# Sliding-window attention on one Trainium2 core: each mask product cut into four quarters of the TensorE array

### What is the reference?

```python
H, hd, W = (NHEAD, HEAD_DIM, WINDOW)          # 16 heads of 8, a window of 64 keys
q = (x @ Wq.T).reshape(B, S, H, hd).transpose(0, 2, 1, 3)   # k, v alike; B = 2, S = 1024
key_idx = qpos[:, None] + offsets[None, :]    # the last 64 keys, own one included
valid = (key_idx >= 0) & (key_idx < S)
scores = jnp.einsum('bhsd,bhswd->bhsw', q, kw) / hd ** 0.5
scores = jnp.where(valid[None, None, :, :], scores, -jnp.inf)
attn = jax.nn.softmax(scores, axis=-1)
out = jnp.einsum('bhsw,bhswd->bhsd', attn, vw)
```

### Which lines change?

Each mask product becomes four matmuls, one for each quarter of the array, in the order of the score matmuls. A quarter's weights are the 64 x 64 identity at its rows, and what streams are 64 rows of the mask. The masks are laid out anew, so that 64 rows serve both halves: `m0` is needed only for the upper half of the queries of the first M step of a stack, and `wT` (256 wide) replaces `w0T` and the unused `w1T`; its half starts at column 64 or 0. The constants keep their size.

```diff
 CONSTB = [("identb", 128), ("ustrict", 128), ("onesb", 128), 
-          ("w0T", 128), ("w1T", 128), ("m0", 128), ("m1", 128)]
+          ("wT", 256), ("m0", 128), ("m1", 128)]
...
         banks = k.pair(2 * self.wait_slot(w, "max", n))
-        for h in range(2):
-            if dd == 0:
-                mask = k.cbw("m0", 256).unsqueeze(1).to_broadcast([128, 2, 256])
-            else:
-                mask = k.cb("m1").unsqueeze(1).to_broadcast([128, 4, 128])
-            e.matmul(banks[:, h, :], k.cb("identb"), mask, start=True, stop=False, skip_group_check=True)
+        for half in range(2):
+            for h in range(2):
+                r = slice(64 * h, 64 * h + 64)
+                if dd == 0 and half == 0:
+                    mask = k.cbw("m0", 256)[r].unsqueeze(1).to_broadcast([64, 2, 256])
+                else:
+                    mask = k.cb("m1")[r].unsqueeze(1).to_broadcast([64, 4, 128])
+                e.matmul(banks[64 * half:64 * half + 64, h, :], k.cb("identb")[r, r], mask, start=True, stop=False, skip_group_check=True)
...
-        for h in range(2):
-            e.matmul(banks[:, h, :, 0:n], k.cb("identb"), k.cbw("w0T", n).unsqueeze(1).to_broadcast([128, 2, n]),
-                     start=True, stop=False, skip_group_check=True)
+        for half in range(2):
+            for h in range(2):
+                r, o = slice(64 * h, 64 * h + 64), 64 - 64 * half
+                e.matmul(banks[64 * half:64 * half + 64, h, :, 0:n], k.cb("identb")[r, r],
+                         k.cb("wT")[r, o:o + n].unsqueeze(1).to_broadcast([64, 2, n]), start=True, stop=False, skip_group_check=True)
...
-    diag = (key <= qry) & (qry - key <= 63)
-    prev = (qry + 128 - key) <= 63
-    b["w0T"], b["w1T"] = np.where(diag, 0, -BIG), np.where(prev, 0, -BIG)
+    ahead = np.arange(256)[None, :] - 64 - key % 64
+    b["wT"] = np.where((ahead >= 0) & (ahead <= 63), 0, -BIG)
     block = (key % 64 < qry) & (qry <= key % 64 + 64)
-    b["m0"], b["m1"] = np.where(block & ((key >= 64) | (qry >= 64)), 0, -BIG), np.where(block, 0, -BIG)
+    b["m0"], b["m1"] = np.where(block & (qry >= 64), 0, -BIG), np.where(block, 0, -BIG)
```

### Where does the old version spend its time?

One profiled execution on the slowest core, in us unless ns is written; L12 is line 12 of the kernel. 1 busy time (PEld: TensorE's weight loads), 2 busy tenths in 40 slices (PEclk: granted clock), 3 DMA queues, 4 the chain that ended last, 5 costly groups with the idle time before them and its releaser, 6 DMA issues.

```text
span 1534.0 us, 26963 instructions
## 1 busy us (share of the span) xinstructions
PE 1228.8 (80%) x10040; PEld 872.6 (57%) x10040; DVE 1013.5 (66%) x1928; ACT 788.9 (51%) x1629; POOL 700.1 (46%) x689
## 2 busy tenths in 40 slices
PE   6798988324971778778789589988999999986996
PEld 2387877313750334444368334455776777876996
DVE  6898988841224988888473554458976775554774
ACT  4798687102640357777822325546665565331442
POOL 1299987675773700000043300035860881044553
PEclk9699999556995889999989779999999999988998
DMA  6488792113324322211011332110000004001113
GB/s 228 155 297 281 232 362 78 44 50 89 94 74 160 121 68 63 62 52 37 4 31 31 106 118 68 51 64 14 1 1 1 1 1 165 1 29 49 49 46 101
DMA packets 75506, 133.46 MB, mean 87 GB/s; under 512 B 12771, under 2 KB 39846, under 8 KB 74736
## 3 DMA queue, kind: packets, MB, share of 16 engines
q1 hardware_dynamic: 66448, 115.45, 22.7%
q0 software_dynamic: 8064, 13.87, 2.8%
q10 hardware_dynamic: 864, 2.43, 0.5%
HBM read 95.69 MB, written 38.38 MB: 87 GB/s over the span
## 4 chain that ended last, share of the span: by engine, by line
PE 57%; DVE 12%; ACT 8%; POOL 8%; issue 7%; DMA 5%; SPq 2%; POOLq 0%; DVEq 0%; ACTq 0%
PE ps L1925 6%; POOL xe L1177 3%; PE ps L4182 3%; PE ps L707 3%; PE ps L2292 2%; ACT sb_arena L2239 2%; DVE sb_arena L1991 2%; PE ps L2542 2%; PE ps L2275 2%; PE ps L1280 2%; PE ps L665 2%; PE ps L3263 2%; PE ps L4149 1%; PE ps L4150 1%; PE ps L4151 1%
## 5 line engine op out<-in xcount | busy, mean ns | idle before, releaser
L1991 DVE TENSOR_REDUCE sb_arena<-ps 128x2 f32<-128x1024 f32 (+2 forms) x192 | 211.6, 1131 | 57.5 <-PE ps L2528 32.8
L2239 ACT ACTIVATE sb_arena<-ps 128x512 f32<-128x512 f32 (+1 forms) x320 | 160.3, 554 | 55.3 <-PE ps L2292 51.4
L894 DVE TENSOR_TENSOR_SCAN sb_arena<-ps,sb_arena 128x1024 f32<-128x1024 f32 x64 | 144.2, 2279 | 17.1 <-ACT ps L978 16.1
L2023 POOL CAST sb_arena<-sb_arena 128x8 bf16<-128x8 f32 (+2 forms) x32 | 6.5, 204 | 288.0 <-DVE sb_arena L1991 147.8
L1925 PE MATMUL ps<-sb_arena 128*32 128x256 f32 (+3 forms) x1856 | 113.0, 350 | 0.4 <-ACT sb_arena L2481 0.2
L1076 POOL TENSOR_TENSOR sb_arena<-sb_Wreg,sb_arena 128x1024 f32<-128x1024 f32 x32 | 74.5, 2360 | 49.7 <-DMA sb_arena<-bcrows 41.8
L1177 POOL DMA_INDIRECT xe<-sb_arena x80 | 79.6, 995 | 38.1 <-issue 22.5
L1651 POOL DMA_INDIRECT y<-sb_arena x80 | 77.7, 972 | 37.2 <-ACT sb_arena L1597 19.8
L707 PE MATMUL ps<-sb_const,sb_arena 128*128 128x128 f32 x768 | 92.6, 277 | 0.0
L707 PEld LDWEIGHTS ps<-sb_const,sb_arena 128*128 128x128 f32 x768 | 89.6, 194 | 0.5 <-issue 0.5
L2292 PE MATMUL ps<-sb_arena 51*128 51x256 bf16 (+2 forms) x768 | 59.6, 245 | 30.6 <-ACT sb_arena L2239 28.8
(11 more groups left out here) (520 smaller groups left out, 3427.9 us busy)
## 6 DMA issues: line engine op xcount, KB each, us to landing
sb_arena<-bcrows SPq DMA_DIRECT2D x80, 512.0 KB, 5.4
xe<-sb_one SPq DMA_DIRECT2D x31, 260.0 KB, 6.5
sb_Wreg<-e0w SPq DMA_DIRECT2D x24, 256.0 KB, 7.5
sb_arena<-xe SPq DMA_DIRECT2D x16, 325.0 KB, 3.3
y<-sb_zero SPq DMA_DIRECT2D x20, 256.0 KB, 6.5
sb_Wreg<-e1w SPq DMA_DIRECT2D x16, 256.0 KB, 2.8
sb_Wreg<-e3gu SPq DMA_DIRECT2D x1, 4096.0 KB, 12.5
sb_arena<-y SPq DMA_DIRECT2D x6, 512.0 KB, 4.9
```

Of the source, the lines that this page charges most:

```text
L894: e.tensor_tensor_scan(self.hh[i % 3], k.pair(2 * (i % 2)).rearrange("p c t -> p (c t)"), self.dB[i % 3], 0.0, MUL, ADD).then_inc(S.scan.s ...
L1991: e.tensor_reduce(dst, src, AX.X, MAX).then_inc(S.mxr.sem, 1)
L2239: e.activation(self.PT[s % 4][:, 2 * h:2 * h + 2, 0:n], bank[:, :, 0:n], ACT.Exp, scale=self.scale).then_inc(S.ex.sem, 1)
```

### What were the times without the change?

| | |
|---|---|
| median of three runs | 1538.55 us (1533.61, 1538.55, 1546.3) |
| profiled execution, its own time | 1535.77 us |
| its span in the trace | 1534.0 us |
| TensorE busy over the span | 1228.8 us (80%) |
| stage of the change, first M step to last S step | 885.6 to 1004.2 us of the span |
| granted TensorE clock, mean over the span | 0.90 |

### Faster or slower?

Faster: a run takes 0.54% less time than it did.

| | before | after |
|---|---|---|
| median, 16 runs each | 1536.49 us (1528.44 to 1546.3) | 1527.98 us (1521.43 to 1533.38) |
| ratio | | 0.9946, 95% interval 0.9929 to 0.9963 |
| profiled execution, its own time | 1535.77 us | 1531.07 us |
| its span | 1534.0 us | 1529.3 us |

The account below looks back on a forecast made before the run. TensorE was taken to set the stage's pace, with key loads nearly late. Terms of 15.2 us less 1.2 for clock and way in gave 14 us off, 1524 us; range 1515 to 1532, 8 in 10.

Parts of the forecast that it names:

- the way in: Low-clock M steps ahead of the first S step: 1.4 us gained at the start of M step 9, 0 at least.
- M step 24 to 28: Round behind those bound by loads: 3.0 us less 0.2 for two whole-array projections, a gain of 2.8 us.
- the rival of the weights: Scores' weights load only behind the mask, so each mask keeps 0.10 us back: gain 10.7, 1528 us; chance 0.14.
- The mask products: Four quarter matmuls run abreast with no shape change before scores: M masks 0.52 to 0.21 us, S masks 0.42 to 0.16.
- The slower rival: The four mask matmuls pass one behind another, M masks taking 0.85 us: 24 us slower, 1562; chance 0.06.
- TensorE alone, 10.4 us for a stack: TensorE's own work for a stack of four blocks falls by 3.0 us, from 13.4 to 10.4.
- the wait behind the exponential: Where two S steps follow with no M step between, the value product newly waits 0.12 us for ScalarE.
- The key loads: New waits of 1.9 us before M steps 16, 20, 24: rounds of 12.3 us, each gaining 1.1.
- 0.1 for the semaphore: In the load-bound rounds, 0.1 us added to 0.93 + 11.3 between opening blocks, making 12.3 us.
- M step 28 is spared: No new key wait at M step 28, since the first output projections stretch the round beyond what loads need.
- The clock: Low clock behind waits: 1.2 us off the sum; as a rival, 4 to 8 us lost, 1531; chance 0.12.
- a low clock between 904 and 990: Named sign, in the trace of the stage, that would show the forecast wrong.

Follow-up runs that it names:

- e3: The changed kernel with SyncE's six key loads of a new stack issued ahead of the wait for the maxima to land; 0.9874, 1517.2 us.
- e10: The changed kernel once more, nothing altered, for a second trace; 0.9932, 1525.45 us.
- e6: The changed kernel with eight useless mask matmuls ahead of the wait for loads at M steps 16, 20 and 24; 0.9918, 1524.37 us.
- e5: The changed kernel with whole-array masks kept in the first nine M steps; 0.994, 1526.53 us.
- e2: The changed kernel with quarter masks in the S steps only, M masks over the whole array as before; 0.9954, 1528.63 us.
- e8: The changed kernel with early key loads, plus useless matmuls ahead of the waits of M steps 4 and 8 and the first S step; 0.9885, 1516.55 us.
- e4: The kernel before with only the key loads issued ahead of the wait for the maxima to land; 0.999, 1532.76 us.
- e7: The changed kernel with early key loads and whole-array masks in the first nine M steps; 0.9885, 1515.42 us.
- e1: The changed kernel with quarter masks in the M steps only, S masks over the whole array; 0.9982, 1531.38 us.
- e9: The changed kernel with early key loads and each S step's exponential on half its columns, the rest left out; 0.9868, 1515.82 us.

### Why was the prediction right or wrong?

The time forecast was 1524, the change was forecast to gain 14 us, and it gained 8.3. The mechanism held in the blocks and rounds; two terms of the sum were much too large (the way in and M step 24 to 28), and the sentences that they rest on were wrong. The 1528 measured flatters the forecast: the sum started from a median of 1538.6 of three executions, which is 1536.5 over sixteen, so 2.1 us of a miss of 5.7 are hidden in the time. That 1528 is also the time of the rival of the weights is chance, as the first rows below show.

- **The mask products.** Forecast 0.21 and 0.16 us from mask to scores; measured 0.24 and 0.17 to 0.19. The quarters work abreast, and the change of shape is gone. The slower rival (0.8 us from mask to scores) and that of the weights (0.31) are refuted by the same rows. The Trainium skill ("TensorE: Matmul & The Clock Gate", Part 3, The mechanism) has weight loads overlap only with matmuls of another row group; here the 0.17 us of an S mask leave no room for a load of 0.10 behind it, and the loads of the scores' weights start in the trace at 923.82, together with the first mask. This row disagrees with the page.
- **TensorE alone, 10.4 us for a stack.** e3 shows 10.40, of which some 0.2 are still the keys. From M step 28 to the end of the stage the gain was 5.1 us (36.80 to 31.71), where 2.8 and 2.5 were forecast; the wait behind the exponential 0.12 us, as forecast.
- **The key loads.** Forecast: three rounds of 12.3 us, waits of 1.9. Measured: 12.69, 12.68, 12.68, waits of 2.42, 0.96 and 2.42; the middle one is short because the clock was low ahead of it. The place is free 929.58 - 928.73 = 0.85 us behind the opening mask (0.93 forecast), but from the queue's start to the next round's start are 928.73 - 916.90 = 11.83 us where 11.4 were taken. The transfers themselves took no longer than forecast: the DMA share is 0.00 from 928.0, 11.1 us behind 916.90 (11.2 and 11.4 were read). The step that was mis-sized is "0.1 for the semaphore": TensorE starts 0.7 us behind the end of the last transfer (0.5 in the second round, 0.8 in the third, and 0.7 at M step 16 of e10). The same reading makes the "0.65 us to spare" too large. The release comes 1.7 to 1.9 us behind the end of the last key issue at M steps 16, 20 and 24, after and in e10; in the kernel before, M step 16 starts 925.35 - 923.42 = 1.9 us behind it, so by this estimate at most 0.3 us were to spare. The three rounds gave 2.2 us and not 3.3. That was a size, not a mechanism; and with the wait for the maxima between 1.8 and 4.2 us over the traces without early key loads, a sum from one round of one trace was too sure of it.
- **The way in** is the step that failed: "1.4 us of gain at the start of M step 9, with 0 as the lower end", and 2.4 in the three blocks behind it. M step 12 gained -0.3 us in the trace after and 1.9 in e10, where 3.8 were forecast. The M steps did get shorter, but TensorE then waited 3.73 us at M step 4 and 1.50 at M step 8, on transfers that I had not asked about. GpSimd's last operation for stack 1 did come earlier, 14.3 us behind M step 0 and not 16.0, much as forecast; but the first S step did not, 15.6 us in place of 14.9. The step that failed is "at most 0.7 us of what the M steps save there counts", read from a DMA share of 0.00: the S step starts when the way back of the maxima is released, 2.1 to 2.3 us behind its issue before and after alike, so next to nothing of the M steps' saving could count, and in this trace the landing ahead of it took 3.36 us where it had taken 2.27. Behind it the three blocks ran at the low clock (10.04 us; at the full clock they take 7.5 to 7.8). The lower end had been named, and taken for unlikely.
- **M step 24 to 28** is the other: 2.8 us forecast, -0.2 measured, 1.5 in e10, 3.1 in e6. The sentence "a slow stretch of 3.4 us costs 1.7 us of work, mostly inside the next wait" overlooked that behind the third wait there is little to hide it. The low clock lasted 6.8 us there, and cost 2.5 us by the comparison with e6. The other 0.8 us, and the whole of what e10 lost in this round at the full clock, answer the sentence "M step 28 is spared": it waited for keys in three of the five traces with the changed S steps and no early loads (0.70 after, 1.50 in e10, 0.92 in e5), those in which the maxima took 3.1 to 4.2 us to land, and not in the other two (e2 and e6, 1.9 and 2.0 us).
- **The clock** was put at 1.2 us off the sum, and as a rival with a chance of 0.12 and 4 to 8 us. It was that rival that came in part, and with it the sign "a low clock between 904 and 990": 15.2 us of terms, 8.3 measured. Of the 8.4 us between the terms and the stage's 6.8 in the trace after, 4.1 are the way in with its blocks, 3.0 M24 to 28, 1.1 the loads and 0.2 the rest. With the clock high the three blocks are 2.2 us shorter (e8), and M24 to 28 is 3.3 us shorter in e6, 2.5 of it by the clock: the clock holds most of the second and about half of the first, and the rest is the keys of M step 28 and what leads up to M step 9.

What the runs do not settle is why the clock rises when it does. With the nine M masks of the way in over the whole array the low clock of the way in was over by 14.6, 12.6, 12.5, 13.0 and 19.7 us (before, e4, e2, e7, e5), with quarters by 18.9 to 23.1 (after, e1, e3, e6, e9, e10), and by 15.5 with fillers (e8). That is an association over single traces, and the times of e5 and e7 cannot be told from those of the changed kernel and of e3. The waits on the way in became longer as well, and the two were not varied apart.

### What carries over to other kernels?

When an operation on the bounding engine becomes cheaper, look for the next latest chain in each round, with its own start: here a DMA queue had at most some 0.3 us to spare in 13.4 (an estimate), so some three quarters of the saving of a round (2.3 of 3.0 us) turned into waiting until the queue's order was changed too. Count the way of a transfer up to the start of who waits for it, not up to the last byte: here 0.5 to 0.8 us lay between. In this kernel the two edits together gave more than twice the first (1.26% against 0.54%) where the second alone gave nothing. Waits that an edit creates on TensorE are not only lost time, the clock can be low in the work behind them; price that for the last wait of a row, where little hides it. Masks and scores that use the same quarters of the array spare a change of shape of 0.10 us each time.

### What was unexpected of the hardware?

- **The clock can fall with one wait in a round, and does not always.** In the kernel after, the clock was 0.50 from 929.6 to 933.0, behind a wait of 2.42 us, and from 953.5 to 960.3, within and behind another; behind that of 0.96 it stayed at 1.00. In e10 it stayed behind 2.40 us and fell for 3.4 us behind 1.98, and in e1 it stayed behind 2.02. With the same places filled by useless matmuls (e6) it showed 1.00 throughout. From M step 12 to the end of the stage it fell in four of the five traces that have such a wait of over 1.5 us (after, e10, e2, e5, not e1), and in none of the seven others.
- **A small transfer's landing varies.** The maxima's way to DRAM took from 1.8 to 4.2 us from issue to release in the rounds from M step 12 to 28 of the kernels without early key loads (L1877 to L1883: 2.03 before, 2.13 after, 3.64 in e1, 3.35 in e2, 1.82 and 3.11 in e10, 4.24 in e5), which only shows where a queue waits for it and something waits for the queue.
- **A transfer is over before who waits for it can start.** In the kernel after, the share of the DMA engines is 0.00 from 928.0, and TensorE, idle by then, starts at 928.73; the profile puts the wait down to these keys. In three other such rounds (two after, one in e10) the gap is 0.5 to 0.8 us.
